# Three quarters of the query projection and the key bias inside the first round of attention

**Profile.** The page is one execution under the profiler, slowest core; times in us unless marked ns, Lnnn a source line. Parts: engine busy times, 40 slices in busy tenths (PEclk is TensorE's granted clock), DMA queues, the critical chain, the costliest instruction groups (busy, mean ns, idle before and its releaser), DMA issues.

```text
span 3463.7 us, 42418 instructions; the slowest of 8 cores (3444.0 to 3463.7 us)
## 1 busy us (share of the span) xinstructions
PE 3149.8 (91%) x14094; PEld 1393.7 (40%) x14378; DVE 1822.0 (53%) x2293; ACT 1060.6 (31%) x1452; POOL 1253.1 (36%) x897
## 2 busy tenths in 40 slices
PE   6898888888888866799999999999999999999997
PEld 2343333333333322344444444444444444444443
DVE  4448999999999822132333333333323345655653
ACT  4444555555666522211111111111111111111211
POOL 0235777777777701000110111111111144444443
PEclk9999999999999988899999999999999999999999
DMA  8963555444444379555554566656666576565554
GB/s 212 244 200 76 122 123 127 111 110 110 110 109 101 71 129 190 116 116 116 115 127 102 146 157 168 153 135 156 155 159 156 145 160 144 143 145 137 140 134 107
DMA packets 672583, 474.17 MB, mean 137 GB/s; under 512 B 584154, under 2 KB 584410, under 8 KB 672368
## 3 DMA queue, kind: packets, MB, share of 16 engines
q1 hardware_dynamic: 605168, 246.18, 35.1%
q0 software_dynamic: 67200, 225.26, 23.3%
HBM read 234.66 MB, written 109.05 MB: 99 GB/s over the span
## 4 chain that ended last, share of the span: by engine, by line
PE 65%; DVE 17%; issue 9%; DMA 3%; SPq 3%; ACT 2%; DVEq 1%; POOL 1%; ACTq 0%; POOLq 0%
PE PS L590 25%; PE PV L605 25%; PE EP L304 6%; DVE mv L808 4%; SPq L1371 3%; DVE x L771 2%; PE G L340 2%; DVE g L763 2%; DVE Cs L787 2%; PE Mq L574 2%; DVE x L747 2%; DVE dl L803 1%; DMA xqT<-sc_xn 1%; DVE bst L639 1%; DVE bst L640 1%
## 5 line engine op out<-in xcount | busy, mean ns | idle before, releaser
L590 PE MATMUL PS<-KT,qT 128*128 128x512 bf16 x4015 | 904.1, 380 | 13.3 <-ACT P L1113 8.9
L605 PE MATMUL PV<-V,PT 128*128 128x512 bf16 x4015 | 899.9, 379 | 4.3
L590 PEld LDWEIGHTS PS<-KT,qT 128*128 128x128 bf16 x4096 | 402.0, 98 | 495.7 <-issue 15.8
L869 DVE TENSOR_REDUCE mxs<-PS 128x1 f32<-128x1024 f32 x256 | 313.5, 1225 | 535.5 <-PE PS L590 535.5
L605 PEld LDWEIGHTS PV<-V,PT 128*128 128x128 bf16 x4096 | 400.5, 98 | 483.6
L1261 POOL DMA_DIRECT2D sc_z<-zs x96 | 51.8, 539 | 1179.3 <-PE PS L590 1116.0
L1113 ACT ACTIVATE P<-PS,nb 128x2048 bf16<-128x2048 f32 x128 | 250.0, 1953 | 372.8 <-DVE nb L882 372.6
L1108 ACT ACTIVATE al<-nb,nb 128x1 f32<-128x1 f32 x96 | 28.3, 295 | 893.9 <-DVE nb L885 893.9
L498 PE MATMUL PY<-WrT,xnT 128*128 128x512 bf16 x1002 | 269.9, 427 | 25.9 <-DVE x L771 23.7
L1175 POOL TENSOR_TENSOR ea<-dl,A_bc 128x1024 f32<-128x1024 f32 x64 | 174.1, 2721 | 256.1 <-ACT dl L1031 218.0
L304 PE MATMUL PF<-W_eff,xn2T 128*128 128x512 bf16 x1002 | 230.0, 379 | 1.2
(11 more groups left out here) (161 smaller groups left out, 3523.6 us busy)
## 6 DMA issues: line engine op xcount, KB each, us to landing
xr<-x SPq DMA_DIRECT2D x128, 512.0 KB, 4.0
sc_z<-zs POOLq DMA_DIRECT2D x96, 512.0 KB, 4.7
zl<-sc_z POOLq DMA_DIRECT2D x96, 512.0 KB, 5.9
qT<-sc_qT POOLq DMA_DIRECT2D x128, 256.0 KB, 5.0
sc_x<-x SPq DMA_DIRECT2D x64, 256.0 KB, 3.1
sc_xn<-xn3b SPq DMA_DIRECT2D x64, 256.0 KB, 2.1
V<-sc_xn POOLq DMA_DIRECT2D x64, 256.0 KB, 7.9
x2l<-sc_x POOLq DMA_DIRECT2D x32, 512.0 KB, 5.5
```

The source lines that it names most:

```text
L590: ins = t.matmul(PS[:, b * 512:(b + 1) * 512], qT[m % 3][:, c, :], KT[r % 2][:, c, b * 512:(b + 1) * 512], start=(c == 0), stop=(c == 7))
L605: ins = t.matmul(PV[:, h * 512:(h + 1) * 512], PT[n % 2][:, j, :], V[r % 2][:, j, h * 512:(h + 1) * 512], start=(j == 0), stop=(j == 15))
L869: v.reduce_max(mxs[:, m % 4, h:h + 1], PS[:, h * 1024:(h + 1) * 1024], AX).then_inc(mx_v, 1)
```

**Old kernel.**

| what | value |
|---|---|
| median of 3 runs | 3465.49 us (3461.01 to 3472.23) |
| profiled execution | 3465.6 us, span of its slowest core 3463.7 us |
| PE busy in the span | 3149.8 us, 91% |
| 1240 to 1438 us (queries) | PE 118.1 us busy, PE clock 0.82, DMA share 0.87, 164 GB/s |
| 1500 to 1700 us (first round) | PE 199.1 us busy, clock 1.00, DMA share 0.57, 116 GB/s |
| L574, query matmuls, waits | 79.4 us for the transposed xqT |
| L860, product for kap | 32 x 1225 ns; waits 131.2 us for xg |
| PT from P, 512 KB transposes | 4.3 us to landing |

**Computes.**

```python
x = x + attn_a(layernorm(x))      # projections, softplus, cumulative sum along the sequence
x = x + ffn(layernorm(x))
# attention over all 8192 positions, width 1024:
h = layernorm(x)
q = h @ Wq.T + bq;  k = h @ Wk.T + bk;  v = h @ Wv.T + bv
p = softmax(q @ k.T / 32)
x = x + p @ v
x = x + ffn(layernorm(x))
```

**Patch.** Pass 2 stores each tile of sc_xn3 in two halves, so that the own tokens fill tiles 0 to 31 and the other half tiles 32 to 63. With that a query transpose takes 128 rows instead of 64, and the chunks are taken in the order 0, 2, 1, 3. Query groups 0 and 1 are transposed at the end of pass 2 and computed before attention. Groups 2 to 7 are computed inside steps 0 to 11 of the first round, four blocks a step, into EP, and VectorE, not ScalarE, moves them out. kap is computed inside the first round, one tile a step, from rows (xo) loaded in that step. The first chunk's keys and values are loaded without waiting for queries; the second chunk is loaded in steps 14 to 29, one piece a step.

```diff
+CHUNK = (0, 2, 1, 3)
+def chunk_piece(r, q):
+    if r == 0:
+        return q - 14 if 14 <= q < 30 else None
     a, b = q * 10 // 16, (q + 1) * 10 // 16
...
 # TensorE, before attention
-        for j in range(8):
-            t.wait_ge(xqT_ld[j % 2], 128 * (j // 2 + 1))
...
+        for v in range(16):
+            if v >= 4:
+                t.wait_ge(q_cp, v - 3)
+            queries(t, v, Mq[v % 4][:, :])
 # TensorE, attention step n
                 scores(n + 2)
+            if 0 <= n < 12:
+                for v in range(16 + 4 * n, 20 + 4 * n):
+                    if v < 18:
+                        t.wait_ge(q_cp, 16)
+                    else:
+                        t.wait_ge(q_cp, v - 1)
+                    queries(t, v, EP[:, (v % 2) * 512:(v % 2) * 512 + 512])
...
 # VectorE
-        for j in range(8):
-            v.wait_ge(xg_ld[j % 2], 32 * (j // 2 + 1))
...
+        def key_bias(q):
+            landed(v, xo_ld, q)
+            if q > 0:
+                v.wait_ge(kq_v, q)
+            v.scalar_tensor_tensor(junk2[:, :], xo[q % 2][:, :], ISQ, c2b[:, :], ALU.mult, ALU.mult,
+                                   accum_out=kap[:, q:q + 1]).then_inc(kq_v, 1)
+            v.wait_ge(kq_v, q + 1)
+            v.tensor_scalar_add(kap[:, q:q + 1], kap[:, q:q + 1], dotb[:, 9:10]).then_inc(kap_v, 1)
+        def queries_out(u):
+            j, e = u // 8, u % 8
+            v.wait_ge(q_mm, u + 1)
+            if e == 0:
+                landed(v, q_st, j - 2)
+            v.tensor_scalar_add(qo[j % 2][:, :, e, :], EP[:, (u % 2) * 512:(u % 2) * 512 + 512],
+                                c_col[:, e:e + 1]).then_inc(q_cp, 1)
...
 # VectorE, attention step n, behind sums(n - 1)
+            if n + 2 < NQ:
+                key_bias(n + 2)
             if n + 2 < NS:
                 maxima(n + 2, 0)
...
                 maxima(n + 2, 1)
                 bias(n + 2)
+            if 0 <= n < 12:
+                for u in range(16 + 4 * n, 20 + 4 * n):
+                    queries_out(u)
...
 # GpSimd
+    def store_q(g, j):
+        g.wait_ge(q_cp, 8 * (j + 1))
+        g.dma_start(out=sc_qT[4 * j:4 * j + 4, :, :].rearrange("a p c -> p a c"),
+                    in_=qo[j % 2][:, :, :, :]).then_inc(q_st[j % 2], 16)
+    def load_xo(g, q):
+        if q >= 2:
+            g.wait_ge(kq_v, q - 1)
+        g.dma_start(out=xo[q % 2][:, :], in_=sc_xn3[q, :, :]).then_inc(xo_ld[q % 2], 16)
 # GpSimd, before attention: all 16 pieces of V, then xo 0 and 1, store_q(0), qT 0 to 2, store_q(1)
 # GpSimd, attention step n, behind the wait for z_v n, the store of sc_z and load_qT(n + 3)
+            if 0 <= n and n + 2 < NQ:
+                load_xo(g, n + 2)
+            if 0 <= n < 12 and n % 2 == 1:
+                store_q(g, 2 + n // 2)
...
 # SyncE, pass 2
-                y.dma_start(out=sc_xn3[i, :, :], in_=xn3b[i % 2][:, :]).then_inc(xn3_st[i % 2], 16)
+                for h in range(2):
+                    y.dma_start(out=sc_xn3[32 * h + i // 2, 64 * (i % 2):64 * (i % 2) + 64, :],
+                                in_=xn3b[i % 2][64 * h:64 * h + 64, :]).then_inc(xn3_st[i % 2], 16)
+            if n in (NT - 2, NT - 1):
+                y.wait_ge(y_mm, NT)
+                for p in range(2):
+                    y.wait_ge(xn3_st[p], 32 * 8)
+                flip_queries(y, n - NT + 2)
...
 # SyncE, before attention
-        for j in range(8):
...
+        for j in range(16):
+            flip_keys(y, 0, j)
+        flip_queries(y, 2)
+        flip_queries(y, 3)
 # SyncE, attention step n, behind flip_p(n + 1)
+            if n in (2, 4, 6, 8):
+                flip_queries(y, n // 2 + 3)
```

More of the change, by code:

```diff
@@ L30, in folds_before @@
     return sum(n for k, n in FOLD_AT.items() if k < g)
-def chunk_piece(q):
+CHUNK = (0, 2, 1, 3)
+def chunk_piece(r, q):
+    if r == 0:
+        return q - 14 if 14 <= q < 30 else None
     a, b = q * 10 // 16, (q + 1) * 10 // 16
@@ L195, in build @@
     bkB = qa.new("bkB", [128, 8, 128], BF16)
-    c2b = qa.new("c2b", [128, 1024], F32)
     ch = [Arena(nc, zone2), Arena(nc, zone1)]
@@ L210, in build @@
     zl = [at.new(f"zl{p}", [128, 1024], F32) for p in range(2)]
-    xg = [nc.alloc_sbuf_tensor_at(f"xg{p}", [128, 4, 1024], BF16, offset=at.at - 16384 + p * 8192)
-          for p in range(2)]
+    xo = [nc.alloc_sbuf_tensor_at(f"xo{p}", [128, 1024], BF16, offset=at.at - 8192 + p * 2048) for p in range(2)]
+    c2b = nc.alloc_sbuf_tensor_at("c2b", [128, 1024], F32, offset=at.at - 4096)
     junk2 = at.new("junk2", [128, 1024], BF16)
@@ L280, in build @@
     xqT_ld = ring("xqT_ld", 2)
-    xg_ld = ring("xg_ld", 2)
+    xo_ld = ring("xo_ld", 2)
     q_mm, q_cp, kq_v, kap_v = S("q_mm"), S("q_cp"), S("kq_v"), S("kap_v")
@@ L566, in tensor_queries, with queries @@
         t.wait_ge(m_cp, 16)
-        for j in range(8):
-            t.wait_ge(xqT_ld[j % 2], 128 * (j // 2 + 1))
[L569 to L576, removed]
+        for v in range(16):
+            if v >= 4:
+                t.wait_ge(q_cp, v - 3)
+            queries(t, v, Mq[v % 4][:, :])
+    def queries(t, v, ps):
+        j, e = v // 8, v % 8
+        if e == 0:
+            t.wait_ge(xqT_ld[j % 2], 64 * (j // 2 + 1))
+        for k in range(8):
+            ins = t.matmul(ps, M[:, k, e * 128:(e + 1) * 128], xqT[j % 2][:, k, :], start=(k == 0), stop=(k == 7))
+        ins.then_inc(q_mm, 1)
     def tensor_attention(t):
@@ L584, in scores @@
             if m == 0:
-                t.wait_ge(kap_v, 1)
+                t.wait_ge(c2_v, 1)
+                t.wait_ge(s0_v, 1)
+                t.wait_ge(ccol_v, 2)
             else:
@@ L599, in values @@
             if n == 0:
-                t.wait_ge(q_cp, 64)
+                t.wait_ge(q_cp, 16)
             else:
@@ L853, in vector_queries @@
         v.wait_ge(c2_v, 1)
-        for j in range(8):
-            v.wait_ge(xg_ld[j % 2], 32 * (j // 2 + 1))
[L856 to L862, removed]
         v.wait_ge(s0_v, 1)
-        v.tensor_scalar_add(kap[:, :], kap[:, :], dotb[:, 9:10]).then_inc(kap_v, 1)
     def vector_attention(v):
+        def key_bias(q):
[9 more added lines that the diff above has]
+            v.wait_ge(q_mm, u + 1)
+            if e == 0:
+                landed(v, q_st, j - 2)
+            v.tensor_scalar_add(qo[j % 2][:, :, e, :], EP[:, (u % 2) * 512:(u % 2) * 512 + 512],
+                                c_col[:, e:e + 1]).then_inc(q_cp, 1)
         def maxima(m, h):
@@ L876, in bias @@
             if r == 0:
-                if m == 0:
-                    v.wait_ge(kap_v, 1)
+                v.wait_ge(kap_v, m + 1)
                 v.scalar_tensor_tensor(ms[:, 3:4], ms[:, 2:3], -ISQ, kap[:, q:q + 1], ALU.mult,
@@ L1062, in normal3 @@
             if i >= 2:
-                landed(s, xn3_st, i - 2)
+                s.wait_ge(xn3_st[i % 2], 32 * (i // 2))
             s.activation(xn3b[i % 2][:, :], x2[i % 2][:, :], AF.Identity, bias=m[:, 3:4],
@@ L1093, in scalar_queries @@
         s.wait_ge(ccol_v, 2)
-        for j in range(8):
-            if j >= 2:
-                landed(s, q_st, j - 2)
+        for j in range(2):
             for e in range(8):
@@ L1210, in load_v @@
     def load_v(g, c, j):
-        g.dma_start(out=V[c % 2][:, j, :], in_=sc_xn3[16 * c + j, :, :]).then_inc(V_ld[c % 2], 16)
+        g.dma_start(out=V[c % 2][:, j, :], in_=sc_xn3[16 * CHUNK[c] + j, :, :]).then_inc(V_ld[c % 2], 16)
+    def store_q(g, j):
[6 more added lines that the diff above has]
+        g.dma_start(out=xo[q % 2][:, :], in_=sc_xn3[q, :, :]).then_inc(xo_ld[q % 2], 16)
     def load_qT(g, m):
@@ L1221, in gpsimd_queries @@
         for p in range(2):
-            g.wait_ge(xn3_st[p], 16 * NT // 2)
+            g.wait_ge(xn3_st[p], 32 * NT // 2)
+        for j in range(16):
+            load_v(g, 0, j)
         g.wait_ge(c_done, 1)
         g.wait_ge(c2_done, 1)
[L1225 to L1237, removed]
+        load_xo(g, 0)
+        load_xo(g, 1)
+        store_q(g, 0)
         load_qT(g, 0)
@@ L1240, in gpsimd_queries @@
         load_qT(g, 2)
[L1241 to L1244, removed]
+        store_q(g, 1)
         g.dma_start(out=bv_bc[:, :], in_=rows_d[4:5, :].to_broadcast([128, 1024])).then_inc(bv_ld, 16)
@@ L1263, in gpsimd_attention @@
                 load_qT(g, n + 3)
+            if 0 <= n and n + 2 < NQ:
+                load_xo(g, n + 2)
+            if 0 <= n < 12 and n % 2 == 1:
+                store_q(g, 2 + n // 2)
             if NQ <= n + 1 < NS:
+                if n + 1 == NQ:
+                    g.wait_ge(kq_v, NQ)
                 g.wait_ge(z_v, n)
@@ L1267, in gpsimd_attention @@
                 g.dma_start(out=zl[(n + 1) % 2][:, :], in_=sc_z[(n + 1) % NQ, :, :]).then_inc(zl_ld[(n + 1) % 2], 16)
-            if 0 <= n < LAST and chunk_piece(q) is not None:
-                if chunk_piece(q) == 0 and r == 0:
+            if 0 <= n < LAST and chunk_piece(r, q) is not None:
+                if chunk_piece(r, q) == 0 and r == 0:
```

(29 more changed lines are left out.)

**Outcome.** Slower: a run takes 1.5% more time than it did.

The changed kernel took 3519.06 us (median of 4 runs, lowest 3515.62), the kernel before, run beside it, 3468.86 us: a ratio of 1.0149, 95% interval 1.0121 to 1.0177, so 50 us, or 1.5%, slower. Medians here include executions in which one die ran at a lower clock; the ratios leave these out, and so does the time of the run with its rows one step earlier, which is that of a single execution. The profiled execution took 3518.35 us, span of its slowest core 3516.8 us, against 3463.7 us before.

What follows compares the result with a forecast made beforehand. TensorE, full in attention, was taken to wait on VectorE, held by late key-bias rows. Terms: -148 us ahead of attention, +137 in steps 0 to 11, +32 in steps 12 to 29, sum +21: 3486 us, range 3440 to 3520.

Steps and rivals of the forecast that it cites:

- Where the time goes: Whole kernel: 148 us saved ahead of attention, 137 us given back in steps 0 to 11, 32 us in steps 12 to 29.
- The mechanism: Steps 0 to 11: late row delays key bias, maxima and emptying of EP; TensorE's third block waits until 14.1 us, not 10.4.
- The row's landing: Key-bias row, third transfer in its step: issued 3.2 us after the scores start, landing 5 to 8 us later.
- The first scores: Ahead of attention: 8 MB of transposes and loads at about 150 GB/s, some 55 us from 1233 us; start 1290 us, 148 saved.
- The steps with queries: Steps 0 to 11: half a group each, 6.9 us, plus waiting for EP; 25.2 us a step, 12 x 11.4 = 137 us.
- the row cited: Profile row behind the 0.7 us allowance: after a 4.5 us wait TensorE took 9.30 us instead of 7.07 for 32 matmuls.
- The steps without queries: Steps 12 to 29: late row delays the exponential; every second step waits 2 to 3 us; 1.8 us a step, 32 us.

**Why the prediction had the direction right and the size wrong.**

The main cause of the slowdown is that the row for the key bias is loaded in the step that uses it, third in its queue, and that VectorE runs in order: it waited 261.8 us for these rows in all. With the load moved one step earlier and nothing else changed, the kernel took 3411.7 us in one execution, 107 us less than the changed kernel, and TensorE had no gap from step 1 to step 30. Without that wait the change would have been a gain of 1.7% (with the first two query blocks moved out of EP ahead of the key bias as well, the ratio to the kernel before was 0.9826).

Point by point:

- Where the time goes. The forecast saw a gain ahead of attention given back in steps 0 to 11 and 12 to 29. That held: 52 of the 53.1 us between the spans lie ahead of step 30.
- The mechanism. It said that the row lands late, that the maxima and the emptying of EP stand behind it on VectorE, and that TensorE waits for EP. In steps 1 to 11 the third query block started 14.0 us after the scores (median; 13.7 to 15.1 us in nine of them, 17.0 and 17.6 us in two), and 14.1 us was forecast. Putting EP's first two blocks ahead of the key bias, with the row as late, brought the steps from 26.6 to 20.7 us.
- The row's landing. The forecast put it 5 to 8 us after its issue and named the loads of V for it, but those took 7.0 to 9.1 us; its sum used about 5.2 us. In steps 1 to 11, without loads of V or transposes of keys beside it, the row did take 5.2 us (median), so the typical step came out right without support from the rows that were named. In steps 12 to 29, nearly all with both beside it, it took 7.1 us (median).
- The first scores: forecast at 1290 us, 148 us saved; measured 1295.5 us, 143 us. The reason given, transposes and loads that share the DMA engines, held on six of eight cores when V's loads were put behind those of the queries: the keys took 27 to 33 us instead of 48 to 62 us. On the other two they still took 40 and 52 us, and why is open. The sum itself, 8 MB at 150 GB/s, was close by luck: from 1229 to 1296 us the slowest core moved 12.75 MB, for the stores and loads of queries, the rows and a bias were left out, and it moved them at 190 GB/s. The first three blocks of scores ran partly at the low clock, and from the first scores to step 0 went 2.5 us more than before, for which the forecast had no term.
- The steps with queries. Forecast were 25.2 us a step, 12 times 11.4 us, 137 us (its parts, 6.9 + 3.7 + 0.7, add to 11.3). Measured: 6.9 us in step 0, whose row was issued 17 us ahead of its scores, and 12.8 us in each of steps 1 to 11, 148 us. Of the 26.6 us, 20.7 are TensorE's own work, 4.15 the wait for EP (45.7 us in 11 steps; 3.7 were forecast), and 1.6 slow matmuls after the wait. For these 0.7 us were allowed with no working, although the row cited had lost 2.2 us over 32 matmuls. In nine of the eleven steps the pair of query blocks after the wait took 4.9 to 6.5 us instead of 3.6. Two steps took 30 us: in them xo landed after 7.9 and 8.5 us. Four transposes of xqT were issued in each, but also in two others, where xo took 5.5 and 5.9 us.
- The steps without queries, the term most off: 1.8 us a step forecast, 2.5 us measured, 45 us instead of 32. The pattern is the one forecast: the exponential started 14.0 us after its scores (mean), where near 14 was forecast. But TensorE waited for it in 13 of the 18 steps and not in every second one, 33.5 us in all against some 22 forecast (9 waits of 2 to 3 us). Five of the blocks of scores after a wait ran 1.4 to 2.7 us slow, 9 us in all, about what the forecast left for that.

So the step that failed is the sizing of terms, not the chain. The forecast took one typical step, a wait in every second step without queries, and too little for TensorE's clock after a wait. The sum came to +21 us where +52 was traced and +50 timed. Of the 31 us between, 13 lie in the steps without queries (more waits), 11 in the steps with queries (10 for the low clock, 5 for the longer wait, less 4.5 for the early row of step 0), 5 ahead of the first scores and 2.5 between them and step 0. As the terms were large and of opposite sign (-148 and +169), errors of 3%, 8% and 40% in them were enough to leave the net at less than half of what was measured.

On the clock, the rows show a granted clock of 0.92 of full speed (2.4 GHz) from 1346 to 1639 us, and 1.00 in the same steps with the rows loaded earlier. Nine of the eleven waits, 3.2 to 7.1 us long, were followed by slow matmuls; two, of 3.3 and 3.4 us, were not. After the longest, from 1441.5 to 1447.5 us, the granted clock was 0.53, so nearly all of it at the lower level of 1.2 GHz. The Trainium skill, page "TensorE: Matmul & The Clock Gate", Part 1, "The HAM clock gate", names two states of the array's clock, 2.4 GHz when it has been busy and 1.2 GHz after idling. The trace agrees, with a pair of query blocks at 6.41 us after that wait of 7.1 us against 3.62 us otherwise.

What stays open: how much of the 31 us of waiting for the first keys is a gain in the end, and why two cores still waited 28 and 34 us with V's loads behind. With V's loads behind the keys and the rows earlier the ratio was 0.977, with V's loads in place, the rows earlier and EP emptied first it was 0.9826, and the intervals (0.9718 to 0.9823, 0.979 to 0.9862) overlap. An earlier start of the second chunk than step 14 was not tried.

**What to carry to other kernels.**

When work is moved inside a loop whose main engine is full, load its operand at least one step ahead: the move itself cost only TensorE's own 6.9 us a step, and the same load issued in the step of its use cost 5.9 us more in these steps and 2.5 us in those that had no added work at all. Look at what stands behind a wait on an engine that runs in order; putting the urgent work ahead of the wait cures it too, as long as the step is long enough. And where a forecast is the difference of two large terms, price the clock and the worst step, not only the typical one.

**What the runs showed of the hardware.**

- A load of 256 KB from DRAM that stood first in its queue took 4.1 to 6.0 us from issue to landing (median 4.5). The same load behind 768 KB issued 1.1 us before took 4.3 to 8.5 us (median 5.2). In the steps with four transposes of xqT it was 5.5 to 8.5 us behind the 768 KB and 4.1 to 5.3 us ahead of them; in the others the two hardly differed (4.3 to 5.3 and 4.2 to 6.0 us).
- Sixteen transposes of 256 KB from DRAM took 48 to 62 us on six cores with 4 MB of plain loads beside them and 27 to 33 us on the same cores without them, by the time over which they were issued. On the two other cores they took 51 and 56 us with the loads and 40 and 52 us without; in the run without, these two began some 20 us after the others.
